# One normalised tile moved from GpSimd to ScalarE, and the variance and root of the next batch reordered

**Profiler page.** How to read it: one execution, slowest core, us unless ns; L and a number is a source line. 1 busy time by engine, 2 the same in 40 slices (tenths; PEclk the granted TensorE clock), 3 DMA queues, 4 the chain that set the end, 5 groups by cost and what they waited for, 6 DMA issues and landing times.

```text
span 738.9 us, 14245 instructions
## 1 busy us (share of the span) xinstructions
PE 551.2 (75%) x3647; PEld 412.7 (56%) x3647; DVE 560.6 (76%) x2503; ACT 481.8 (65%) x1155; POOL 614.1 (83%) x651
## 2 busy tenths in 40 slices
PE   4999999999999999999989999999999300000000
PEld 3887887888788878877556566556666200000000
DVE  8999999999999999999789999999999400000001
ACT  5999999898898898998677777777777000000000
POOL 4888888888888888888688888888888888888884
PEclk9999999999999999999999999999999655555555
DMA  8799999999999999995657676667766544444332
GB/s 314 278 339 348 338 341 336 340 324 343 339 332 335 338 344 327 335 346 198 181 83 127 118 118 114 115 121 123 116 117 111 72 36 36 35 35 35 35 34 21
DMA packets 79307, 147.41 MB, mean 200 GB/s; under 512 B 9623, under 2 KB 60492, under 8 KB 66990
## 3 DMA queue, kind: packets, MB, share of 16 engines
q1 hardware_dynamic: 44574, 121.26, 47.5%
q0 software_dynamic: 34704, 25.85, 25.3%
HBM read 69.67 MB, written 77.40 MB: 199 GB/s over the span
## 4 chain that ended last, share of the span: by engine, by line
POOL 34%; DVE 22%; PE 21%; issue 17%; DMA 2%; ACT 2%; DVEq 1%; POOLq 0%; SPq 0%
POOL out_dram L409 17%; POOL xdst L372 10%; PE ps L477 8%; DVE eqs L992 7%; POOL hn L366 7%; PE ps L463 6%; DVE stat L886 3%; DVE stat L975 3%; PE ps L471 3%; DMA out_dram<-xdst,sidx 2%; DVE xs L881 2%; PE ps L541 1%; PE ps L557 1%; PE ps L487 1%; DVE xs L1018 1%
## 5 line engine op out<-in xcount | busy, mean ns | idle before, releaser
L409 POOL DMA_INDIRECT out_dram<-xdst,sidx x196 | 305.0, 1556 | 64.6 <-issue 53.4
L662 ACT ACTIVATE hn<-xs,chain 128x128 f32<-128x128 f32 x539 | 231.7, 484 | 2.7 <-DVE chain L873 2.3
L372 POOL DMA_INDIRECT xdst<-x_dram,dst_i x196 | 192.4, 982 | 33.0 <-issue 32.8
L477 PE MATMUL ps<-lw_sb,hT 128*128 128x128 f32 x1568 | 208.6, 276 | 0.0
L477 PEld LDWEIGHTS ps<-lw_sb,hT 128*128 128x128 f32 x1568 | 191.2, 192 | 1.7 <-issue 1.2
L886 DVE BATCH_NORM_STATS2 stat<-xs 128x6 f32<-128x128 f32 x776 | 177.3, 273 | 0.0
L881 DVE TENSOR_TENSOR xs<-ps,xs 128x512 f32<-128x512 f32 x196 | 132.8, 678 | 9.4 <-PE ps L477 9.2
L463 PE MATMUL ps<-ident,hn 128*128 128x128 f32 x784 | 125.4, 283 | 11.3 <-ACT hn L662 5.4
L366 POOL TENSOR_SCALAR hn<-xs,chain 128x128 f32<-128x128 f32 x245 | 111.2, 458 | 16.2 <-DVE chain L873 8.5
L463 PEld LDWEIGHTS ps<-ident,hn 128*128 128x128 f32 x784 | 85.4, 142 | 61.2 <-issue 31.5
L992 DVE SCALAR_TENSOR_TENSOR eqs<-ps,srcg,before 128x384 bf16<-128x384 f32 x192 | 114.5, 609 | 0.2
(11 more groups left out here) (111 smaller groups left out, 514.6 us busy)
## 6 DMA issues: line engine op xcount, KB each, us to landing
xs<-x_dram SPq DMA_DIRECT2D x48, 1024.0 KB, 7.2
out_dram<-xs SPq DMA_DIRECT2D x48, 1024.0 KB, 4.9
y_dram<-xdst SPq DMA_DIRECT2D x49, 256.0 KB, 2.5
xs<-attr_t_dram SPq DMA_DIRECT2D x49, 100.0 KB
xdst<-x_dram,dst_i POOLq DMA_INDIRECT x196
out_dram<-xdst,sidx POOLq DMA_INDIRECT x196
xs<-x_dram SPq DMA_DIRECT2D x2, 512.0 KB, 4.5
out_dram<-xs SPq DMA_DIRECT2D x4, 256.0 KB
```

Source lines behind the costliest of these rows:

```text
L372: nc.gpsimd.indirect_dma_start(xdst[:, t, :], None, x, bass.IndirectOffsetOnAxis(ap=dst_i[:, t:t + 1], axis=0)).then_inc(gathered_early if ...
L409: nc.gpsimd.indirect_dma_start(out, bass.IndirectOffsetOnAxis(ap=sidx[:, t:t + 1], axis=0), xdst[:, t, :], None, compute_op=ALU.add).then_ ...
L477: last = nc.tensor.matmul(ps[:, QUADS + q, k * P:(k + 1) * P], hT[:, q, k * P:(k + 1) * P], lw_sb[:, :], start=False, stop=(k == QUAD - 1) ...
L662: last = nc.scalar.activation(hn[:, q, k, :], xs[:, s, t, :], ACT.Identity, bias=chain[:, s, 7, t:t + 1], scale=chain[:, s, 6, t:t + 1])
```

**Timings so far.**

| what | value |
|---|---|
| median of 3 runs (lowest, highest) | 740.1 us (739.84, 740.11) |
| the profiled execution's own time; span of its profile | 740.59 us; 738.9 us |
| busy over the span: PE, DVE, ACT, POOL | 551.2, 560.6, 481.8, 614.1 us |
| GpSimd: scatter L409, gather L372, normalised tile L366, mean of one | 1556, 982, 458 ns |
| ScalarE: normalised tile L662, mean of one | 484 ns |
| ScalarE, from the timeline of one batch: three tiles in a row, two in a row | 1.25 us, 0.86 us |
| GpSimd in the chain that ended last | 34% of the span |

**Task.**

```python
h = jnp.maximum(_layernorm(x, axis=-1), 0.0)          # x: (100000, 128) f32
W = relu(edge_attr @ mlp_w1 + mlp_b1) @ mlp_w2 + mlp_b2
messages = W * h[dst]                                  # 25000 edges
agg = segment_sum(messages, src, num_segments=100000)
out = x + (h + agg) @ lin_w + lin_b
```

**Patch.**

`POOL_NORM[3]` goes from 2 to 1, so in every quad ScalarE normalises three tiles and GpSimd one. On ScalarE the root of the next batch, which stood ahead of quad 2's last tile, now stands behind it. On VectorE the variance (`total`, the third step of the chain) now stands ahead of the addition of quad 2 and no longer behind it. The first and last batches use the same helpers, so there too the first edge root stands behind the quad.

```diff
-POOL_NORM = (1, 1, 1, 2)
+POOL_NORM = (1, 1, 1, 1)
...
-            def norm(b, s, q, between=lambda: None):
+            def norm(b, s, q, behind=lambda: None):
...
                 for k in range(QUAD - POOL_NORM[q]):
-                    if k == QUAD - POOL_NORM[q] - 1:
-                        between()
                     t = q * QUAD + k
                     last = nc.scalar.activation(hn[:, q, k, :], xs[:, s, t, :], ACT.Identity,
                                                 bias=chain[:, s, 7, t:t + 1], scale=chain[:, s, 6, t:t + 1])
                 last.then_inc(hn_by_act, 1)
+                behind()
...
                 next_steps[0]()
                 next_steps[1]()
+                next_steps[2]()
                 add_quad(b, s, 2)
-                next_steps[2]()
```

**Forecast.** The prediction took GpSimd to set the 7.0 us node batch, with VectorE longest after the change at near 6.87 us. It summed 740.1 - 6.6 + 0.4 = 733.9 us and predicted 734.0 us, range 730.5 to 737.5.

**Effect.** Run time went down by 0.99%.

| | before | changed kernel |
|---|---|---|
| first comparison: median (lowest, highest) | 739.98 us (739.41, 740.11) | 732.7 us (729.27, 734.36) |
| ratio, 95% interval | | 0.9901 (0.989 to 0.9912) |
| run again later: median (lowest, highest) | 740.34 us (740.22, 740.52) | 725.7 us (725.51, 726.25) |
| ratio, 95% interval | | 0.9804 (0.9788 to 0.9821) |
| profiled execution: time, span | 740.59, 738.9 us | 734.36, 732.6 us |

The kernel is faster by 1.0% in the first comparison and by 2.0% in the second, with not a line of it different. The second one is read under the experiments.

What follows compares the result with a forecast made beforehand.

Steps and rivals of the forecast that it cites:

- GpSimd sets the pace: Node stage: GpSimd, without a free gap, sets the 7.0 us batch; one tile (0.45 us) less leaves it 6.55 us.
- TensorE's late turn: Node stage, before the change: GpSimd's two tiles of quad 3 make TensorE start that quad's turn 0.29 us late.
- ScalarE loses its 0.65 us wait and takes 0.39 us of work: Node batch: ScalarE no longer waits for the variance ahead of the root but gains a tile, 7.0 to 6.74 us.
- VectorE is left as the longest: Node batch: VectorE, 6.8 us without its wait plus some 0.05 us for the early variance, sets a period near 6.87 us.
- 47 periods of 0.14 us: Node stage: each batch period gets 0.14 us shorter over some 47 periods, 6.6 us in all.
- Behind the node stage the time is rigid: Edge scatters after the node stage: 196, one in 1.88 us, so the node stage's gain reaches the end in full.
- 0.4 us given back at the seam: Last node batch before the scatters: ScalarE's extra tile stands on the path and costs about 0.4 us.
- The way to the slower side: Node batches: ScalarE's extra tile delays rectified quads, TensorE waits, 0.1 us more per period, 745 us; slower given 0.05.

**Why the prediction was right, and where it was not.**

The main cause of the outcome: GpSimd, which also issues four gathers per batch, worked without a gap and set a node batch of 7.01 us; the change takes one of its five tiles away. What the batch falls to then depends on the next limits, which lie close together: 6.90 us with the variance left behind the addition, 6.86 us where VectorE's short steps run long beside GpSimd, and 6.68 us, TensorE's own work, where they mostly do not. With the tile moved alone the kernel took 736.77 us, with the reordering alone 741.46 us, with both 732.7 us and, run again, 725.7 us, against 740. The tile gives 3.1 us by itself, the order gives something only on top of it.

1. **GpSimd sets the pace: right.** The tile alone saved 3.1 us, and giving GpSimd its second tile back in another quad raised the changed kernel to 738.33 us at 6.96 us per batch. There and in the kernel before GpSimd waited for no other engine between 100 and 300 us. TensorE's late turn moved along with the tile (0.25 us late in quad 1), so that run alone does not tell the sum of GpSimd's work from its place. Its work per batch was put at 6.55 us; back to back it measured 6.64, because a tile that starts beside VectorE's chain takes 0.53 us and not 0.45.
2. **ScalarE loses its 0.65 us wait and takes 0.39 us of work: right.** The root had no wait in the profile after. The forecast put ScalarE's batch at 6.74 us; when the changed kernel ran again, it kept up with 6.68. What the sum left out is why the early variance matters: it was counted as a wait removed and a cost of 0.05 us on VectorE. With the variance behind the addition the changed kernel took 736.65 us at 6.90 us per batch, so it is worth 4 us against the first comparison's 732.7 us; against the later 725.7 us it was not measured side by side. With the tile moved alone, variance, root, ScalarE's third tile of quad 3, TensorE's turn, the product and the addition follow each other in a ring of 6.90 us. With the root moved as well, VectorE has no wait at 6.90 us, and the variance step behind the addition takes 450 ns where it takes 175 ahead of it; how much is the ring's and how much this step's stays open.
3. **VectorE is left as the longest, a period near 6.87 us: met in the first profile, by luck in part, and failed when the kernel ran again.** The first profile showed 6.86 us with no wait on VectorE. But the same kernel also ran at 6.685 us per batch, and its time then was 725.7 us, outside the forecast range of 730.5 to 737.5. The step that failed is "VectorE is left as the longest", with 6.8 us of its own work and 0.05 us for the early variance (which make 6.85, not 6.87). TensorE, forecast at 6.71 us, is the longest there: its turns come every 6.68 to 6.70 us, and with five tiles' statistics taken over half their columns (0.3 us per batch less on VectorE) the kernel still took 725.55 us at 6.684 us per batch. VectorE's 6.8 us, read from the kernel before, held steps lengthened beside GpSimd: its third Newton step took 312 ns there and 159 when the changed kernel ran again, the first step of `halves` 282 and 188. In the first profile others were long instead (`between` 320 ns, not 175), and that they came to the forecast sum is the luck.
4. **47 periods of 0.14 us: close in the first comparison, less than half of the gain in the later one.** In the first profiled execution the kernel was not ahead after ten batches, and the next 36 gained 0.152 us each, 5.5 us. In the later one the same 36 gained 0.33 us each, 11.8 us.
5. **Behind the node stage the time is rigid: right.** First to last scatter start took 367.1 us before and 366.7 after.
6. **0.4 us given back at the seam: wrong in sign.** From the last of those 36 batches to the first scatter the time fell by 0.5 us, 0.15 of it an ordinary batch's gain. The period that ends at the last batch but one fell from 7.01 to 6.20 us, and what follows grew from 10.60 to 10.87. The wait ahead of the root (0.63 us in the last batch) goes there too, and it is longer than the added tile (0.39 us); that this is the cause is read from the traces and was not tested.
7. **The way to the slower side, ScalarE holding TensorE up: seen, but small.** With the tile moved alone TensorE's turn of quad 3 starts 0.95 to 0.98 us behind the start of the product ahead of it, where 0.89 us is the usual, just as ScalarE's third tile ends. That is under 0.1 us per batch, and never a loss against the kernel before. In the changed kernel that turn is not late.

How the pace of 6.86 us keeps itself up is argued from the traces, not tested by itself. In each of its batches GpSimd waits for VectorE's `shift`, so its tiles stand at a fixed place behind it. One of them then starts together with VectorE's `halves`, VectorE's short steps beside it and beside the next one run longer (`between` 320 ns and not 175), `shift` comes late, and GpSimd waits again. That the wait and the long step go together is shown: both in 29 of 29 batches of the first profile, both in 6 of 30 of the later one. But the wait alone does not bring on the next long batch: in the later profile four of the six long batches were followed by a short one. By the Trainium skill, SBUF — State Buffer, section "Who interferes with whom", a VectorE instruction with two SBUF inputs contends with a GpSimd instruction that reads SBUF, and the later one waits for the whole of the other. The trace agrees with the pairing: the steps of the chain that grew have two SBUF inputs, and the statistics, with one, kept a mean of 273 to 274 ns. It does not agree on the length: in the short batches `between` ran inside the recorded span of the tile and kept its 174 ns, and `total` behind it grew only to 225 ns. Nor are the tiles all that lengthens these steps: with the variance behind the addition, `total` took 450 ns inside the recorded span of a gather. What decides which pace an execution takes stays open. The later comparison and the experiments with the tile or the order alone were made on different chips, and none of the latter was run beside the 725.7 us; a difference between chips is not excluded.

**What to carry to other kernels.**

When several engines are level within a few per cent, take the engine without a gap for the pace, and then follow the ring that its relief leaves behind: here a single early step on VectorE, which looked like nothing more than a moved 0.17 us, at least doubled what the moved tile brought (from 3.1 us to 7.3 or more). A period read from one trace is not an engine's work, and neither is the busy time of an engine without a gap, if its steps can be held up by a neighbour: compare the same step's duration between traces, and the starts of every engine over many batches, to see which one is the steady one. Then look for a wait that appears in all batches of one run and few of another, and for short steps whose duration differs between them. If a changed kernel's times scatter and those of the kernel before do not, run it again before giving its gain a number.

**What the hardware showed that was not expected.**

- One program, the same inputs, two paces: 6.86 and 6.685 us per batch, 732.7 us in one comparison and 725.7 in another. VectorE's own batches were 6.86 and 6.65 us long, both kinds in one trace, the difference in two groups of short steps beside GpSimd's tiles; TensorE's turns came every 6.68 to 6.70 us all the while.
- A VectorE step with two SBUF inputs (`total`, 128x16) that takes 175 ns in the changed kernel took 450 ns in 29 of 29 batches when it stood behind the addition, inside the recorded span of a GpSimd gather.
- Reordering alone, with no work moved, cost 1.6 us (1.0021, 1.0012 to 1.0031) on a kernel whose pace was GpSimd's, although GpSimd's instructions and their order stayed as they were. VectorE's first Newton step took 480 ns there, and 184 in the kernel before.
- The DMA system was not the limit of the kernel before: it moved 337 GB/s in the stretch from 100 to 200 us before, 345 in the changed kernel and 354 when it ran again.
